# One ring of six PSUM banks for all that ScalarE empties, and a new order of every engine's work, in a ConvNeXt layer followed by a Fourier mixing layer

## What was changed

Three things change. `B` now takes its banks from the ring of ScalarE, which has six banks in place of four, and the ring of two for `B` is gone. All numbers in `STAGES` and `LATER` are new, so the order of the steps changes on every engine. The instructions themselves, their sizes and their waits on each other's results stay; the bank waits of TensorE follow from the new lists.

```diff
 STAGES = {
-    1: {"M1": (-22.82, 13.15, NC), "M2": (-5.95, 14.38, NC), "T": (6.54, 13.78, NC),
-        "W1": (16.95, 13.89, NC), "A": (32.43, 14.43, NC)},
-    2: {"B": (8.71, 5.52, KINDS * NG), "W": (30.88, 8.6, ND), "IB": (36.57, 8.74, ND)},
-    3: {"AP": (-9.01, 11.85, NC), "S2": (-5.24, 12.54, NC), "N2": (-11.31, 11.8, NC),
-        "T2": (11.24, 12.07, NC), "F1": (15.48, 11.87, NC), "G": (27.33, 15.86, NC),
-        "F2": (23.91, 17.86, NC)},
-    "next": {"L0S": (66.33, 2.8, NC), "L0N": (71.71, 4.45, NC), "HT": (80.59, 4.28, NC)},
-    "fetch": {"FETCH": (-148.09, 6.39, NC - 3)},
-    "fetch next": {"FETCH NEXT": (204.91, 2.27, 3)},
+    1: {"M1": (-23.35, 13.39, NC), "M2": (-7.21, 14.82, NC), "T": (7.28, 14.86, NC),
+        "W1": (19.42, 13.74, NC), "A": (36.41, 15.35, NC)},
+    2: {"B": (10.56, 5.53, KINDS * NG), "W": (32.01, 7.9, ND), "IB": (37.47, 7.81, ND)},
+    3: {"AP": (-9.84, 12.98, NC), "S2": (-5.77, 13.19, NC), "N2": (-6.46, 12.93, NC),
+        "T2": (8.32, 13.39, NC), "F1": (12.53, 13.76, NC), "G": (35.9, 14.08, NC),
+        "F2": (21.76, 17.82, NC)},
+    "next": {"L0S": (74.59, 3.12, NC), "L0N": (107.71, 4.65, NC), "HT": (81.44, 6.14, NC)},
+    "fetch": {"FETCH": (-70.86, 14.45, NC - 3)},
+    "fetch next": {"FETCH NEXT": (425.68, 3.25, 3)},
 }
 
 LATER = {
-    "act": {"M1": 7.33, "A": 6.66, "B": 7.33, "W": 7.18, "IB": 6.22, "S2": 6.24, "N2": 25.53, "T2": 5.09,
-            "F1": 6.31, "F2": 6.02, "HT": 7.07},
-    "dve": {"M2": 3.75, "T": 1.92, "W1": 3.39, "B": 6.66, "AP": 3.28, "S2": 3.81, "G": -8.49, "F2": 3.73,
-            "L0S": -33.25},
-    "pool": {"T": 14.73, "B": 15.28, "S2": 13.1, "L0S": -12.97, "L0N": 7.61},
-    "sp": {"M2": 81.92, "A": 77.15, "IB": 76.09, "FETCH": -158.46, "FETCH NEXT": -62.49},
+    "act": {"M1": 10.29, "A": 11.11, "B": 10.53, "W": 11.16, "IB": 10.79, "S2": 9.8, "N2": 23.73,
+            "T2": 10.95, "F1": 11.63, "F2": 11.12, "HT": 11.35},
+    "dve": {"M2": 5.93, "T": 2.74, "W1": 2.66, "B": 3.22, "AP": 2.33, "S2": 5.19, "G": -17.38, "F2": 4.36,
+            "L0S": -36.67},
+    "pool": {"T": -23.54, "B": -24.23, "S2": -22.07, "L0S": -59.81, "L0N": -60.72},
+    "sp": {"M2": 51.62, "A": 57.67, "IB": 50.09, "FETCH": -103.33, "FETCH NEXT": -307.4},
     "pe": {},
 }
...
-JOBS = {"HT": [("act", 1)], "M1": [("act", 3)], "B": [("spec", 1)], "M2": [("dve", 1)], "W": [("act", 1)],
+JOBS = {"HT": [("act", 1)], "M1": [("act", 3)], "B": [("act", 1)], "M2": [("dve", 1)], "W": [("act", 1)],
         "IB": [("act", 1)], "T": [("dve", 1)], "W1": [("dve", 2)], "A": [("act", 2)], "AP": [("dve", 1)],
         "S2": [("act", 1)], "T2": [("act", 1)], "F1": [("act", 3)], "F2": [("act", 1)]}
-RING = {"act": 4, "dve": 2, "spec": 2}
-FIRST_BANK = {"act": 0, "dve": 4, "spec": 6}
+RING = {"act": 6, "dve": 2}
+FIRST_BANK = {"act": 0, "dve": 6}
...
-                        dst = bank("B", c, 0, w * PT, 128, "spec")
+                        dst = bank("B", c, 0, w * PT, 128, "act")
```

More of the change, by code:

```diff
@@ L929, in turn @@
                         act.wait_ge(pm_done.sem, pm_done.at(*before(n, c, KINDS * NG, 2)))
-                        re = bank("B", c, 0, w * PT, 128, "spec").rearrange("p (s k) -> p s k", k=PT)[:, :, 0:PT // 2]
+                        re = bank("B", c, 0, w * PT, 128, "act").rearrange("p (s k) -> p s k", k=PT)[:, :, 0:PT // 2]
                         for k, (factor, shift) in enumerate(((0, 2), (5, 6))):
@@ L1063, in turn @@
                         dve.wait_ge(both_done.sem, both_done.at(*before(n, c, KINDS * NG, 2)))
-                        im = bank("B", c, 0, w * PT, 128, "spec").rearrange("p (s k) -> p s k", k=PT)[:, :, PT // 2:PT]
+                        im = bank("B", c, 0, w * PT, 128, "act").rearrange("p (s k) -> p s k", k=PT)[:, :, PT // 2:PT]
                         for k in range(2):
```

## The program it belongs to

```python
# layer 0: depthwise 7x7 conv, layer norm over channels, MLP 96 -> 384 -> 96, residual
h = conv7x7_depthwise(x) + conv_b
h = gelu(layernorm(h) @ w1 + b1) @ w2 + b2
x = x + layer_scale * h
# layer 1, on tokens t of shape (32, 3136, 96)
u = relu(bn1(layernorm(t) @ aw1.T))                  # 192 channels
X = fft(u, axis=tokens, norm='ortho')
xr = relu(X.real * rd - X.imag * idg + rb)           # rd, idg: diagonals of r and i
xi = relu(X.imag * rd + X.real * idg + ib)
t = t + bn2(ifft(xr + 1j * xi, norm='ortho').real @ aw2.T)
f = relu(_fq(_fq(layernorm(t)) @ _fq(fw1).T) + fb1)  # 96 -> 384
t = t + _fq(_fq(f) @ _fq(fw2).T) + fb2               # 384 -> 96
```

## The kernel as it stood

| | |
|---|---|
| time, median of 3 runs (lowest to highest) | 3813.27 us (3811.6 to 3815.08) |
| the profiled execution: own time / span | 3816.05 us / 3814.2 us |
| granted TensorE clock, mean | 0.986 |
| TensorE matmul (PE) busy | 3694.7 us, 97% |
| VectorE (DVE) busy | 2911.5 us, 76% |
| TensorE weight loads (PEld) busy | 2693.3 us, 71% |
| ScalarE (ACT) busy | 2468.8 us, 65% |
| GpSimd (POOL) busy | 1708.0 us, 45% |

### Profiler output for the unedited kernel

How to read it: one execution, slowest core, us unless ns; L and a number is a source line. 1 busy time by engine, 2 the same in 40 slices (tenths; PEclk the granted TensorE clock), 3 DMA queues, 4 the chain that set the end, 5 groups by cost and what they waited for, 6 DMA issues and landing times.

```text
span 3814.2 us, 82893 instructions
## 1 busy us (share of the span) xinstructions
PE 3694.7 (97%) x21010; PEld 2693.3 (71%) x21010; DVE 2911.5 (76%) x9340; ACT 2468.8 (65%) x5250; POOL 1708.0 (45%) x2466
## 2 busy tenths in 40 slices
PE   5999989999999999999999999999999999999985
PEld 3555546777777777777777777777777777777773
DVE  2333345688888888888888888888888888888876
ACT  3444434576767766777777767767777776767765
POOL 2311113455545555555555444444554455555531
PEclk9999999999999999999999999999999999999986
DMA  6877764554554444444444444555544555545432
GB/s 156 211 183 192 185 161 109 136 136 138 138 141 137 134 133 129 133 132 136 135 134 134 135 132 137 139 138 138 141 136 136 141 140 140 141 138 140 130 108 61
DMA packets 397567, 533.54 MB, mean 140 GB/s; under 512 B 214241, under 2 KB 373954, under 8 KB 378146
## 3 DMA queue, kind: packets, MB, share of 16 engines
q1 hardware_dynamic: 381240, 509.71, 48.9%
q10 hardware_dynamic: 14348, 20.64, 2.5%
q0 software_dynamic: 1920, 2.49, 0.3%
HBM read 296.22 MB, written 236.50 MB: 140 GB/s over the span
## 4 chain that ended last, share of the span: by engine, by line
PE 65%; POOL 9%; issue 4%; DVE 4%; DMA 2%; ACT 0%; POOLq 0%; DVEq 0%; SPq 0%; ACTq 0%
PE psum L1161 13%; PE psum L1167 12%; PE psum L1204 8%; POOL h_norm L849 8%; PE psum L1181 5%; PE psum L1192 5%; PE psum L1233 4%; PE psum L1215 3%; PE psum L1256 3%; PE psum L1226 2%; PE psum L1263 2%; PE psum L1240 2%; PE psum L1214 2%; PE psum L1213 2%; PE psum L1173 2%
## 5 line engine op out<-in xcount | busy, mean ns | idle before, releaser
L821 POOL TENSOR_TENSOR scales<-planes,minus_half 112x4 f32<-112x4 f32 (+1 forms) x479 | 634.6, 1327 | 854.5 <-DVE planes L1004 794.0
L878 POOL TENSOR_TENSOR both<-plus,minus 128x224 f32<-128x224 f32 (+2 forms) x768 | 464.7, 626 | 739.1 <-DVE minus L1070 670.6
L1167 PE MATMUL psum<-hid,w_sb 128*96 128x448 f32 x1344 | 542.0, 539 | 0.1
L1161 PE MATMUL psum<-hn,w_sb 96*128 96x448 f32 x1344 | 540.8, 542 | 0.9 <-ACT hn L899 0.8
L533 DVE TENSOR_SCALAR conv_h<-c_psum,c_bias 112x448 f32<-112x448 f32 x192 | 198.9, 1037 | 352.0 <-PE c_psum L481 352.0
L914 ACT ACTIVATE hid<-psum,b_sb 128x448 f32<-128x448 f32 x672 | 411.7, 635 | 86.1 <-PE psum L1161 50.6
L849 POOL TENSOR_SCALAR h_norm<-planes,scales 112x96 f32<-112x96 f32 x868 | 461.3, 547 | 0.3 <-PE psum L1154 0.3
L481 PE MATMUL c_psum<-c_xt,c_toeplitz 128*112 128x448 f32 x1152 | 456.9, 539 | 0.0
L932 ACT ACTIVATE uw<-psum,spec 128x224 f32<-128x224 f32 (+2 forms) x768 | 360.7, 524 | 136.4 <-PE psum L1204 133.7
L1204 PEld LDWEIGHTS psum<-inner_dft,conv_h 112*128 112x128 f32 x2816 | 367.2, 192 | 59.8 <-issue 50.3
L1161 PEld LDWEIGHTS psum<-hn,w_sb 96*128 96x128 f32 x1344 | 250.9, 191 | 198.4 <-issue 170.0
(11 more groups left out here) (126 smaller groups left out, 6901.7 us busy)
## 6 DMA issues: line engine op xcount, KB each, us to landing
outer_spectrum<-outer SPq DMA_DIRECT2D x224, 336.0 KB
conv_h<-outer_spectrum SPq DMA_DIRECT2D x32, 1764.0 KB, 11.2
planes<-x SPq DMA_DIRECT2D x96, 392.0 KB, 10.5
h_tokens<-conv_h SPq DMA_DIRECT2D x24, 1568.0 KB, 7.3
planes<-x SPq DMA_DIRECT2D x32, 1176.0 KB, 7.4
residual_stream<-t SPq DMA_DIRECT2D x224, 168.0 KB, 2.2
inner_inverse<-unmixed SPq DMA_DIRECT2D x224, 168.0 KB, 2.2
t_old<-residual_stream SPq DMA_DIRECT2D x224, 168.0 KB, 2.5
```

The lines of the kernel that those rows point to most:

```text
L821: nc.gpsimd.tensor_tensor(scales[which][:, at:at + w], su[:, :, 5], minus_half[:, 0:w], ALU.pow).then_inc(ready.sem, 1)
L878: last = nc.gpsimd.tensor_tensor(both[:, g % 2, kind, 0:w, k * PT // 2:(k + 1) * PT // 2], half(plus), half(minus), ALU.subtract if k else ...
L1161: pe.matmul(bank("M1", c, m, CW, 128), w1_sb[:, m * 128:(m + 1) * 128], hn[:, c * CW:(c + 1) * CW], start=True, stop=True).then_inc(m1_mad ...
L1167: last = pe.matmul(dst, w2_sb[:, m, :], hid[:, c % 2, m, :], start=(m == 0), stop=(m == KF - 1))
```

## Forecast, written ahead of the run

TensorE's matmuls were taken to bound the loop; removing two of three hidden waits over about 31 turns was worth about 9 to 31 us, taken as 12, giving 3801 us, between 3774 and 3834.

## On the chip

The kernel after took 3852.01 us (median of 4 runs, 3850.8 to 3854.42), the kernel before 3814.18 us beside it (4 runs, 3811.6 to 3816.01): a ratio of 1.01, 95% interval 1.0088 to 1.0113. It is 37.8 us slower, where 12 us less was forecast. The experiments were timed beside other runs of the kernel before (3820.61 and 3812.68 us), so they are compared by their ratios to it.

What follows compares the result with a forecast made beforehand.

Steps and rivals of the forecast that it cites:

- spreads the HT steps from 4.28 to 6.14 apart, so the second should go: TensorE's weight loads wait 10.1 us in 2000 for GpSimd's norm; HT steps standing further apart should remove this.
- The bound: TensorE bounds the loop: matmuls busy 996.5 and 997.7 us in 1000, so only small waits between them can be won.
- The gain of 12 us: Over about 31 loop turns, removing the spectrum and norm waits was taken to save 12 us, at most 31 us.
- The least gain of 9 us: Lower limit of the loop's gain: the 9 us or so by which TensorE's matmuls really idle (5.8 us in 2000).
- The wait for the inverse spectrum: Weight loads wait 10.4 us in 2000 for this transfer; more TensorE work behind the last IB should remove it.
- The third stays: Weight loads' wait for VectorE's W1 result, 9.8 us in 2000, was expected to remain.
- The bank change itself should be nearly neutral: With six banks, one comes round every 5.2 us, before every 3.9 us with four, so most results gain room.
- The strongest way to be slower: B blocks the shared in-order ring; TensorE losing 0.3 us at half the twelve B steps gives about 3870 us; slower: 0.28.

## Looking back

### Why the prediction was wrong

- **Main cause.** The change costs 37.8 us (3814.18 to 3852.01), most of it because, in the new order on the six banks, a loop turn takes 99.84 us in place of 98.44, and TensorE stands idle for 0.98 us of each turn, waiting for GpSimd's last layer norm of the next image (some 0.2 us before). GpSimd is late because it stands idle for 3.55 us waiting for VectorE's variance of the last row normalisation (S2 6), with six of the seven norm steps behind it in its list. With that one step and one norm step exchanged in GpSimd's list, nothing else, the kernel took 3819.68 us, a ratio of 1.0001 (0.9992 to 1.0011) to the kernel before; with GpSimd's list left alone and VectorE doing that variance earlier, so that GpSimd waits 1.3 us less, the ratio was 1.0019 (1.0009 to 1.0029).
- **The step that failed: "spreads the HT steps from 4.28 to 6.14 apart, so the second should go".** The prediction held that the wait for GpSimd's norm, 10.1 us in 2000, would go, because TensorE's transposes of the norms now stand further apart. It looked only at the reader's list. The maker's list decides: GpSimd's norms come in order behind whatever stands ahead of them, and that waits for VectorE. The weight loads' wait grew to 25.6 us in 2000, and the matmuls' own from 3.7 to 19.6 us. The only way to lose that the prediction priced was the `B` banks; that the new order could make an operand late, it put at nothing.
- **The bound was right for the kernel before, and forecast nothing.** TensorE does bound the loop there, and no matmul was added; but its idle time grew from 2.3 to 3.5 us in 1000 to 12.4 us. A bound of 99.7% busy says how much can be won and nothing of what a new order can lose.
- **The gain of 12 us was not there even without the loss.** With the one exchange in GpSimd's list, the weight loads' wait for the norm is no longer in the list, and that for the inverse spectrum is down from 10.4 to 4.2 us in 2000; yet a turn takes 98.66 us, 0.2 us more than before. These two waits were hidden behind earlier matmuls for the most part: in the kernel before, the matmuls themselves waited 0.9 us in 2000 for the spectrum and 3.7 for the norm. The least gain of 9 us was worked out from all 5.8 us of TensorE's idle time in 2000, of which these two are 4.6.
- **The wait for the inverse spectrum did go, and was replaced.** The prediction expected more work behind the last IB step to cover the transfer, and the wait of 10.4 us in 2000 is not in the list any more. Its count was too high: by TensorE's two lists it is one more A, one more F2 and three more HT (not two, two and four), with one F1 and one T. That this work did it is not shown alone: with the norm's wait cured, 4.2 us of the wait are back. And the same matmuls now wait 11.2 us for VectorE to empty their bank, so the term brought nothing.
- **"The third stays" missed as well**: the wait of line 1173 for a bank that VectorE empties of W1's results, 9.8 us before, is not in the list after.
- **"The bank change itself should be nearly neutral" was wrong.** It rested on the mean time in which a bank comes round, which says nothing of the one user that is late. In the old order, with VectorE's B steps moved only as far as the ring needs, the shared ring made the kernel 18% slower (4507.39 us, ratio 1.1809), with 240.7 us of waits in 2000 for banks that B held, and a granted clock of 0.94 in place of 1.00. In the new order as it stands the six banks cost some 0.6%: the ratio to the kernel before is 1.0039 on the old rings and 1.01 on the six banks. Only with the one exchange in GpSimd's list are the six banks ahead, 3819.68 us against 3834.35 on the old rings without the exchange. The exchange on the old rings was not run; there the norm cost the weight loads 1.5 us in 2000.
- **The strongest way to be slower named a price near the result, by a mechanism that did not act.** About 3870 us was given for TensorE losing 0.3 us at half of the B steps. In the kernel after, a B bank is free in time: in one turn its last matmul ends at 2038.5 us, VectorE's last instruction on it at 2041.2, and TensorE needs the bank at 2041.7. The 2.7 us of holding was right, and weight loads waited only 3.7 us in 2000 for it. That 3870 us came as near to 3852 as it did is luck.
- **The two changes cost more together than the order alone.** The order alone lost 0.39% with the same 3.55 us of GpSimd idle, but the matmuls' idle time for the norm was only 0.7 us in 2000: weight loads waited at banks instead (24.5 us for ScalarE), and the last norm was done 38.3 us into the turn, just in time. On the six banks those bank waits are nearly gone (3.8 us), but the last norm is done at 39.2 us, as GpSimd takes 0.9 us longer for the same work, and TensorE waits for it. In the two kernels that cure the loss it is done at 38.0 and 38.1 us. Some 0.6 of the 0.9 us fall on one small power instruction that runs beside a cast of VectorE there; how the six banks bring that about stays open.

### What to carry to other kernels

When each engine has one fixed list, read a new order on the engine that makes an operand, not only on the one that reads it: look for a step that waits for a third engine and stands ahead of work on the loop's path. An engine that is 44% busy can bound the loop by the place of one step. And banks shared in one ring are as good as the slowest of their users is prompt: the same six banks cost 18% in one order and some 0.6% in another.

### What the runs showed of the hardware

GpSimd's small power instruction (`scales`, 112x4) takes 1.00 to 1.04 us in most places, but 1.65 and 1.64 us at 2109.49 and 2117.31, where VectorE begins its cast of `hq` (0.86 us) at 2109.42 and 2117.23. GpSimd's next instruction, too, starts 1.65 and 1.64 us later. Of those that the timeline of the kernel after shows singly from 700 to 3700 us, all 56 that ran beside this cast took 1.64 or 1.65 us, and none of the other 364 took more than 1.04. The Trainium skill, SBUF — State Buffer, section SBUF: two separate sides, says that GpSimd and some VectorE instructions take one port pair as an exclusive lock, so that one waits for the whole of the other. The trace fits that only in part: the 0.6 us more are less than the 0.79 us that the cast had still to run. Whether this cast takes that lock, no run here tested.

The gap at the last norm repeats in every turn, 20 times in 2000 us at 1.0 us or less. The Trainium skill, Perfetto Trace Analysis, section Optimization Strategy, says that such a gap, on the engine that should be saturated, can mean too little SBUF or PSUM for the next tile. Here the measurement decides otherwise: the gap went with the place of one step in GpSimd's list, and all banks and buffers stayed as they were.
